# Attention scores of two units at once, from both row halves of TensorE, with one bank for the transposes of probabilities

## The chip, the cores and the metric

One Trainium2 chip, one of its cores. The metric is the time of one execution on the device in microseconds. The kernel before has a median of 737.53 us over three runs (736.52 to 737.72).

## The reference

Eight images of 256 x 256 go through a gray and edge filter, one transformer block with a causal window in the attention, and a mixture of experts. The change touches the attention alone:

```
gray = sum_c w_c x_c;  h = (|scharr_x * gray| + |scharr_y * gray|) / 2       # (8, 256, 256)
t = layernorm(h);  n = layernorm(t) * w + b
Q, K, V = n Wq, n Wk, n Wv        # 16 heads of 16;  Q, K = rope(Q), rope(K)
scores = Q K^T / 4, masked to 0 <= query - key < 125
a = softmax(scores) V
t = t + (a Wo) * ls1;  t = t + mlp(layernorm(t)) * ls2;  h = h + t
out = h + experts(layernorm(h))   # top 4 of 16, and a shared one
```

## The kernel before

The five engines each run an order written out by hand, and wait on semaphores for each other. The first half of the span (up to about 400 us) goes through the images one after the other. One call of `step(i, u, front, tail)` on each engine makes the attention of image i; mixed into it are the front of image i + 1 (`conv`, `norm_turn`, `project_qk`, `project_v`, `turn_qk`) and the tail of image i - 1 (`project_out`, `norm2_turn`). The first step has no tail and the last has no front but the columns of the first hidden layer (`raw_column`) in its place. The middle six have both. Behind them come the hidden layers and the experts, which the change does not touch.

The attention of one image is 12 units, one per slot n of a step. Heads stand in `QKT` in the two row halves of the array: partitions 0 to 63 hold one head of a pair, 64 to 127 the other, and each contraction is 64 rows (each part of a head, high and low, counts). A unit is a group g = n // 3 (half g % 2 of the rows, pairs 4 * (g // 2) and the next three) and a kind k = n % 3: k = 0 is the near unit, 4 pairs with queries and keys 0 to 127; k = 1 and 2 are far units, 2 pairs each, queries 128 to 255 with all 256 keys. Each fills one bank of 512 columns, which begins with the mask, written by a matmul of the identity (`idb`) with the mask in all 128 rows; the scores are added on it.

A unit goes through these hands:

- TensorE, `scores` (L667): mask and scores into bank S[k]; it waits until the exponentials of unit n - 3 have left that bank.
- VectorE, `row_max` (L1357): the negative maximum of each row.
- ScalarE, `exps` (L1030): exponentials into `prob`, two buffers.
- TensorE, `turn_probs` (L688): four transposes of 128 x 128 into TP[n % 2], one of two banks; it waits for the exponentials and for the copy of unit n - 2.
- VectorE, `pT_copy` (L1364): the copy from there to `pT`, which has a half for even and a half for odd groups; it waits for the attend of group g - 2.
- TensorE, `attend` (L695): when a group's three units are copied, 32 matmuls with V and with ones into the one bank O, at four positions of 32 columns; VectorE's `divide` (L1369) divides after two groups.

TensorE's order in a slot n is (L732): scores of n + 2, `turn_probs(n)`, then what is mixed in: the convolution of the next image behind slot 0, the output projection behind slot 2, `norm_turn` ahead of `turn_probs(4)`, attend 0 and the query/key projections behind it, `project_v` behind slot 5, `norm2_turn` and attend 1 behind slot 7, `turn_qk` behind slots 8 to 11 (two each), attend 2 behind slot 10. At the end come scores 0 of the next image, attend 3 and scores 1. VectorE's order in a slot is (L1377): row maximum n + 2, copy n, then the edge sum (slot 0), the first root and norms (1), the residual (2), its statistics (3), rope (4, 5), the second root and norm (4), and the QKT copies (8 to 11); `divide(i, 0)` stands ahead of slot 8 and `divide(i, 1)` between the first two maxima of the next image. ScalarE has the exponentials n + 1 first in slot n. The eight banks are S 0 to 2, TP two, O one, and Fb two, which all that is mixed in shares.

## Time and profile before

| what | value |
|---|---|
| median of three runs | 737.53 us |
| the profiled execution, and its span | 742.54 us, 740.8 us |
| PE busy | 645.6 us (87%) |
| PEld busy (weight loads) | 479.2 us (65%) |
| DVE busy | 478.5 us (65%) |
| ACT busy | 350.5 us (47%) |
| POOL busy | 310.7 us (42%) |
| granted clock of TensorE, mean of the span | 0.957 |
| L692 PE, transposes of probabilities | x384, 63.3 us |
| L683 PE, scores | x256, 53.0 us |
| L1367 DVE, copies to pT | x96, 65.4 us |
| L1361 DVE, row maxima | x96, 64.7 us |

Busy times of one engine are the union of its instructions; matmuls overlap, so one alone lasts longer than the distance to the next (a matmul of L692 has a mean of 288 ns, and four of them with their distances 0.66 us). PE is TensorE, PEld its weight loads, DVE VectorE, ACT ScalarE, POOL GpSimd. In a timeline the bracket at a line's end is the time for which the engine stood before it, and what released it. The clock is the share of 2.4 GHz: 1.00 is that, 0.50 is 1.2 GHz.

### The profile page before, as it was taken

The numbers are of one execution on the slowest core, as the hardware profiler recorded it, in microseconds if no ns is written. First come the engines' busy times: TensorE is split into PE (matmuls) and PEld (weight loads), VectorE is DVE, ScalarE is ACT, GpSimd is POOL, SyncE is SP. The second block draws the span as 40 slices with busy tenths as digits, with TensorE's granted clock in tenths as the row PEclk, the third lists the DMA queues.
The fourth block names the chain that finished last, engine by engine and source line by source line (L and its number), as shares of the span: only waits on it lengthen the run. The fifth ranks groups of instructions, "written<-read, shape, count | busy, mean of one in ns | idle before, by whom it ended". The sixth has DMA issues, their size and how long they took to land.

```text
span 740.8 us, 14047 instructions
## 1 busy us (share of the span) xinstructions
PE 645.6 (87%) x4347; PEld 479.2 (65%) x4347; DVE 478.5 (65%) x1133; ACT 350.5 (47%) x748; POOL 310.7 (42%) x278
## 2 busy tenths in 40 slices
PE   3578899999999999899898989987879999999882
PEld 1254655556556565655566978776668888888772
DVE  2335759588695976859674718576854444438885
ACT  2043525335362443526557567662535555544553
POOL 2370804517144271404336744667621111117773
PEclk9799999999999999999999989998879999999997
DMA  6108080260804306032002003333223555433443
GB/s 188 46 2 276 2 276 2 89 190 2 276 0 160 116 23 211 0 112 72 0 1 94 16 16 114 136 116 141 80 69 111 162 157 157 153 106 89 134 123 112
DMA packets 61757, 76.53 MB, mean 103 GB/s; under 512 B 6872, under 2 KB 54792, under 8 KB 61448
## 3 DMA queue, kind: packets, MB, share of 16 engines
q1 hardware_dynamic: 55560, 59.08, 25.4%
q0 software_dynamic: 6144, 16.79, 6.9%
q8 instruction: 28, 0.46, 0.3%
q14 instruction: 25, 0.20, 0.1%
HBM read 31.75 MB, written 44.04 MB: 102 GB/s over the span
## 4 chain that ended last, share of the span: by engine, by line
PE 50%; DVE 26%; issue 10%; ACT 6%; POOL 4%; DMA 3%; DVEq 0%; SPq 0%; POOLq 0%; ACTq 0%
PE bank L586 21%; PE bank L595 6%; PE bank L712 5%; POOL picked L572 4%; DVE negmax L1361 3%; PE bank L628 3%; PE bank L692 3%; PE bank L599 2%; PE bank L649 2%; PE bank L683 2%; DVE pT L1367 2%; PE bank L896 2%; DVE aoT L1373 2%; DMA picked<-xs,index 2%; DVE root L1274 2%
## 5 line engine op out<-in xcount | busy, mean ns | idle before, releaser
L1036 ACT ACTIVATE prob<-bank,negmax 128x128 f32<-128x128 f32 (+1 forms) x256 | 89.9, 424 | 81.9 <-DVE negmax L1361 81.6
L1367 DVE COPY pT<-bank 128x512 f32<-128x512 f32 x96 | 65.4, 682 | 15.1 <-PE bank L692 15.1
L692 PE MATMUL bank<-idf,prob 128*128 128x128 f32 x384 | 63.3, 288 | 9.9 <-ACT prob L1036 9.4
L1361 DVE TENSOR_REDUCE negmax<-bank 128x2 f32<-128x512 f32 (+1 forms) x96 | 64.7, 680 | 4.6 <-PE bank L683 3.5
L549 POOL DMA_INDIRECT xs<-XR,index x48 | 48.3, 1006 | 30.1 <-DVE index L1540 16.4
L565 POOL DMA_DIRECT2D xs<-tile_y x32 | 17.4, 543 | 99.9 <-issue 99.9
L445 POOL TENSOR_TENSOR qkr<-rcos,rsin 128x512 f32<-128x512 f32 x16 | 20.3, 1270 | 88.7 <-DVE rsin L1327 88.7
L595 PE MATMUL bank<-gray,band 128*128 128x512 f32 x96 | 46.5, 621 | 12.1 <-DVE band L1425 12.1
L692 PEld LDWEIGHTS bank<-idf,prob 128*128 128x128 f32 x384 | 41.1, 142 | 22.7 <-ACT prob L1036 13.2
L572 POOL DMA_INDIRECT picked<-xs,index x48 | 48.7, 1014 | 16.8 <-issue 14.7
L683 PEld LDWEIGHTS bank<-QKT 64*128 64x128 f32 x256 | 35.4, 186 | 30.9 <-issue 30.9
L586 PE MATMUL bank<-XT,W 128*128 128x512 f32 x160 | 54.9, 406 | 0.0
L586 PE MATMUL bank<-W,Xhigh 128*128 x256 | 47.0, 306 | 8.8 <-DVE Xlow L1648 6.8
L465 POOL TENSOR_TENSOR Hb<-Hb,x 128x512 f32 (+1 forms) x8 | 10.3, 1285 | 102.4 <-DVE x L1340 102.3
L683 PE MATMUL bank<-QKT 64*128 64x128 f32 (+1 forms) x256 | 53.0, 307 | 0.0
L649 PE MATMUL bank<-idf,qks 128*128 128x128 f32 x256 | 37.6, 283 | 13.6 <-DVE QKT L1333 8.1
L586 PEld LDWEIGHTS bank<-W,Xhigh 128*128 128x128 f32 x256 | 37.4, 194 | 15.8 <-issue 15.5
L586 PE MATMUL bank<-W,sh_high 128*128 128x256 f32 x160 | 33.3, 307 | 15.4 <-DVE sh_low L1615 15.2
L1288 DVE TENSOR_TENSOR Hb<-edge 128x512 f32 (+1 forms) x8 | 6.4, 795 | 55.2 <-ACT edge L985 55.2
L649 PEld LDWEIGHTS bank<-idf,qks 128*128 128x128 f32 x256 | 29.6, 145 | 18.1 <-issue 10.7
L1655 DVE TENSOR_TENSOR tile_hid<-bank,tile_silu 128x256 f32<-128x256 f32 x32 | 13.6, 424 | 41.9 <-ACT tile_silu L1190 41.9
L586 PEld LDWEIGHTS bank<-W,sh_high 128*128 128x128 f32 x160 | 27.1, 205 | 20.4 <-DVE sh_low L1615 19.9
(196 smaller groups left out, 1724.9 us busy)
## 6 DMA issues: line engine op xcount, KB each, us to landing
xs<-pattern SPq DMA_DIRECT2D x6, 4224.0 KB, 14.8
xt<-xs SPq DMA_DIRECT2D x64, 128.0 KB, 2.1
staged<-in_expertsT SPq DMA_DIRECT2D x17, 384.0 KB, 4.0
xin<-in_x SPq DMA_DIRECT2D x24, 256.0 KB, 6.8
xs<-tile_y POOLq DMA_DIRECT2D x32, 128.0 KB, 2.3
xs<-tile_y SPq DMA_DIRECT2D x32, 128.0 KB, 1.8
result<-Hb SPq DMA_DIRECT2D x16, 128.0 KB, 2.1
xs<-pattern SPq DMA_DIRECT2D x1, 1280.0 KB, 11.0
```

The lines of the kernel that those rows point to most:

```text
L549: pool.indirect_dma_start(out=xs, out_offset=bass.IndirectOffsetOnAxis(ap=index[:, b, t, k:k + 1], axis=0), in_=XR[:, b % 2, t], in_offset ...
L572: pool.indirect_dma_start(out=got[t % GOT][:, k], out_offset=None, in_=xs, in_offset=bass.IndirectOffsetOnAxis(ap=index[:, t // BT, t % BT ...
L586: mm = pe.matmul(dst, left, right, start=(first and n == 0), stop=(last and n == len(steps) - 1))
L595: pe.matmul(Fb[f][:], band[:, f, dx], gray[:, v, :, dx:dx + D], start=(dx == 0), stop=False)
L628: mm = pe.matmul(Fb[1 - t][:], hT[:, c, t * P:t * P + P], wqk[:, c], start=(c == 0), stop=(c == KC - 1))
L649: mm = pe.transpose(Fb[1 - half][:, j * P:j * P + P], qks[:, t, qk, heads].rearrange("p h a d -> p (h a d)").bitcast(F32), idf[:])
L683: mm = pe.matmul(S[k][:, slot * keys:slot * keys + keys], QKT[r, u, 0, pair, 0:P] if k == 0 else QKT[r, u, 0, pair, P:T], QKT[r, u, 1, pai ...
L692: mm = pe.transpose(TP[n % 2][:, q * P:q * P + P], prob[:, n % 2, q * P:q * P + P], idf[:])
L712: mm = pe.matmul(dst, left, src, start=(half == 0 and part == 0 and t == 0), stop=(half == 1 and part == 1 and t == 1), skip_group_check=True)
L1036: a = act.activation(prob[:, n % 2, h * keys:h * keys + keys], S[k][:, h * keys:h * keys + keys], ACT.Exp, bias=negmax[:, u, n, h:h + 1])
L1361: dve.tensor_reduce(negmax[:, u, n, 0:heads], S[k][:].rearrange("p (h k) -> p h k", h=heads), AX.X, ALU.max, negate=True).then_inc(sem["ne ...
L1367: dve.tensor_copy(pT[:, n // 3 % 2, 4 * (n % 3):4 * (n % 3) + 4], TP[n % 2][:].rearrange("p (q k) -> p q k", q=4)).then_inc(sem["pT_copied ...
```

## The change

The units are numbered anew (`unit(n)`): o = n // 6, kind k = n % 6 // 2, half n % 2, so that two neighbours are the same kind of the same pairs in the two row halves. `scores(i, u, d)` makes units 2d and 2d + 1: both masks, and then the score matmuls of the two in turn, one from rows 0 to 63 and one from rows 64 to 127, into two of four banks S[n % 4]. The pair is issued ahead of every even slot's transposes; the wait is for the exponentials up to unit 2d - 3. The fourth S bank is taken from TP, which has one bank left, and `turn_probs(n)` waits for the copy of unit n - 1. In a half of `pT` the three kinds now arrive at every second slot, so attend 0 and 1 stand behind slots 6 and 7, attend 2 behind slot 11 and attend 3 behind the first pair of the next image; each waits for the copy of its last unit (4, 5, 10, 11), and `pT_copy(n)` for the attend that last read that half: copy 6 for attend 0, copy 7 for attend 1. In slot 4 `norm_turn` comes ahead of the scores. The orders of VectorE, ScalarE, GpSimd and SyncE are the same, and so is the number of all instructions that compute.

```diff
--- before.py
+++ after.py
@@ -236,7 +236,7 @@
         table = sb("table", [1, WORDS + TILE_MAX], I32)
 
         bank = [ps(f"bank{n}", [P, 512]) for n in range(8)]
-        S, TP, O, Fb = bank[0:3], bank[3:5], bank[5], bank[6:8]
+        S, TP, O, Fb = bank[0:4], bank[4], bank[5], bank[6:8]
 
         def w(eng, signal, value):
 
@@ -260,6 +260,10 @@
             (b1c[:], b1), (b2[:], b2_rows), (ls2[:], ls2_rows), (gate[:], gateT),
             (earlier[:], before_me))
         route_constants = ((first[:], route), (place_value[:], word_places))
+
+        def unit(n):
+
+            return n // 6, n % 6 // 2, n % 2
 
         def at(n, count):
 
@@ -664,38 +668,43 @@
                     pe.wait_ge(sem["rope_terms"], 6 * (l + 3))
                 turn(Fb[0], xhat).then_inc(sem["x2T_done"], 1)
 
-            def scores(i, u, n):
-                g, k = n // 3, n % 3
-                if n == 0:
+            def scores(i, u, d):
+
+                o, k, _ = unit(2 * d)
+                if d == 0:
                     pe.wait_ge(sem["qkT_act"], 4 * i + 2)
-                if n == 1:
+                if d == 1:
                     pe.wait_ge(sem["qkT_act"], 4 * i + 4)
-                if n == UNITS // 2:
+                if o == 1:
                     pe.wait_ge(sem["qkT_dve"], 4 * i + 4)
-                w(pe, sem["exp_done"], UNITS * i + n - 2)
+                w(pe, sem["exp_done"], UNITS * i + 2 * d - 2)
                 heads = range(4) if k == 0 else range(2 * k - 2, 2 * k)
                 keys = P if k == 0 else 2 * P
                 m = (msk0 if k == 0 else msk1)[:].unsqueeze(1).broadcast_to([P, len(heads), keys])
-                pe.matmul(S[k][:].rearrange("p (h k) -> p h k", k=keys), idb[:], m, start=True, stop=False)
-                r = slice(ROWS * (g % 2), ROWS * (g % 2) + ROWS)
+                both = [S[(2 * d + half) % 4] for half in range(2)]
+                for half in range(2):
+                    pe.matmul(both[half][:].rearrange("p (h k) -> p h k", k=keys), idb[:], m, start=True, stop=False)
                 for slot, j in enumerate(heads):
-                    pair = 4 * (g // 2) + j
-                    mm = pe.matmul(S[k][:, slot * keys:slot * keys + keys],
-                                   QKT[r, u, 0, pair, 0:P] if k == 0 else QKT[r, u, 0, pair, P:T],
-                                   QKT[r, u, 1, pair, 0:keys], start=False, stop=(slot == len(heads) - 1))
-                mm.then_inc(sem["scores_done"], 1)
+                    pair = 4 * o + j
+                    for half in range(2):
+                        r = slice(ROWS * half, ROWS * half + ROWS)
+                        mm = pe.matmul(both[half][:, slot * keys:slot * keys + keys],
+                                       QKT[r, u, 0, pair, 0:P] if k == 0 else QKT[r, u, 0, pair, P:T],
+                                       QKT[r, u, 1, pair, 0:keys], start=False, stop=(slot == len(heads) - 1))
+                        if slot == len(heads) - 1:
+                            mm.then_inc(sem["scores_done"], 1)
 
             def turn_probs(i, n):
                 pe.wait_ge(sem["exp_done"], UNITS * i + n + 1)
-                w(pe, sem["pT_copied"], UNITS * i + n - 1)
+                w(pe, sem["pT_copied"], UNITS * i + n)
                 for q in range(4):
-                    mm = pe.transpose(TP[n % 2][:, q * P:q * P + P], prob[:, n % 2, q * P:q * P + P], idf[:])
+                    mm = pe.transpose(TP[:, q * P:q * P + P], prob[:, n % 2, q * P:q * P + P], idf[:])
                 mm.then_inc(sem["pT_done"], 1)
 
             def attend(i, u, g):
 
                 o, half = g // 2, g % 2
-                pe.wait_ge(sem["pT_copied"], UNITS * i + 3 * g + 3)
+                pe.wait_ge(sem["pT_copied"], UNITS * i + 6 * o + 5 + half)
                 if g == 0:
                     pe.wait_ge(sem["ones_set"], 4)
                     pe.wait_ge(sem["v_ready"], 2 * (i + 1))
@@ -731,13 +740,11 @@
 
             def step(i, u, front, tail):
                 for n in range(UNITS):
-                    if n + 2 < UNITS:
-                        scores(i, u, n + 2)
                     if front and n == 4:
                         norm_turn(i + 1)
+                    if n % 2 == 0 and n + 2 < UNITS:
+                        scores(i, u, n // 2 + 1)
                     turn_probs(i, n)
-                    if n == 4:
-                        attend(i, u, 0)
                     if not front and n in RAW_SLOTS:
                         raw_column(RAW_SLOTS.index(n))
                     if front and n == 0:
@@ -754,13 +761,12 @@
                     if front and n >= 8:
                         turn_qk(i + 1, 2 * (n - 8))
                         turn_qk(i + 1, 2 * (n - 8) + 1)
-                    if n in (7, 10):
-                        attend(i, u, n // 3 - 1)
+                    if n in (6, 7):
+                        attend(i, u, n - 6)
+                attend(i, u, 2)
                 if front:
                     scores(i + 1, 1 - u, 0)
-                attend(i, u, NG - 1)
-                if front:
-                    scores(i + 1, 1 - u, 1)
+                attend(i, u, 3)
 
             pe.wait_ge(sem["band_ready"], 6)
             pe.wait_ge(sem["halo_band_loaded"], 16 * 4)
@@ -773,7 +779,6 @@
             for n in range(8):
                 turn_qk(0, n)
             scores(0, 0, 0)
-            scores(0, 0, 1)
             pe.wait_ge(sem["const_b"], 16 * len(later_constants))
             step(0, 0, True, False)
             with pe.Fori(0, (NIMG - 2) // 2) as j:
@@ -1028,12 +1033,12 @@
                                    scale=norm_wb[:, 2, c:c + 1], bias=norm_wb[:, 3, c:c + 1]).then_inc(sem["h2_ready"], 1)
 
             def exps(i, u, n):
-                k = n % 3
+                _, k, _ = unit(n)
                 heads, keys = (4, P) if k == 0 else (2, 2 * P)
                 act.wait_ge(sem["negmax_ready"], UNITS * i + n + 1)
                 w(act, sem["pT_done"], UNITS * i + n - 1)
                 for h in range(heads):
-                    a = act.activation(prob[:, n % 2, h * keys:h * keys + keys], S[k][:, h * keys:h * keys + keys],
+                    a = act.activation(prob[:, n % 2, h * keys:h * keys + keys], S[n % 4][:, h * keys:h * keys + keys],
                                        ACT.Exp, bias=negmax[:, u, n, h:h + 1])
                 a.then_inc(sem["exp_done"], 1)
 
@@ -1355,16 +1360,16 @@
                                       ALU.subtract, ALU.mult).then_inc(sem["xhat2_ready"], 1)
 
             def row_max(i, u, n):
-                k = n % 3
-                heads = 4 if k == 0 else 2
+                heads = 4 if unit(n)[1] == 0 else 2
                 dve.wait_ge(sem["scores_done"], UNITS * i + n + 1)
-                dve.tensor_reduce(negmax[:, u, n, 0:heads], S[k][:].rearrange("p (h k) -> p h k", h=heads),
+                dve.tensor_reduce(negmax[:, u, n, 0:heads], S[n % 4][:].rearrange("p (h k) -> p h k", h=heads),
                                   AX.X, ALU.max, negate=True).then_inc(sem["negmax_ready"], 1)
 
             def pT_copy(i, n):
                 dve.wait_ge(sem["pT_done"], UNITS * i + n + 1)
-                w(dve, sem["pv_done"], NG * i + n // 3 - 1)
-                dve.tensor_copy(pT[:, n // 3 % 2, 4 * (n % 3):4 * (n % 3) + 4], TP[n % 2][:].rearrange("p (q k) -> p q k", q=4)).then_inc(sem["pT_copied"], 1)
+                o, k, half = unit(n)
+                w(dve, sem["pv_done"], NG * i + 2 * o + half - 1)
+                dve.tensor_copy(pT[:, half, 4 * k:4 * k + 4], TP[:].rearrange("p (q k) -> p q k", q=4)).then_inc(sem["pT_copied"], 1)
 
             def divide(i, o):
```

## Rows read from the trace of the kernel before

**Rows 1.** The page, part 4: the chain that ended last, shares by engine.

```profile
PE 50%; DVE 26%; issue 10%; ACT 6%; POOL 4%; DMA 3%; DVEq 0%; SPq 0%; POOLq 0%; ACTq 0%
```

**Rows 2.** Busy time by stretch: us, PE, PEld, DVE, ACT, POOL, clock, DMA, GB/s.

```profile
140.78:185.13 44.35, 41.32 (x306) 26.04 (x305) 33.83 (x78) 19.49 (x49) 18.14 (x15) 1.00 0.37 117
185.13:229.50 44.37, 41.33 (x306) 26.04 (x305) 33.74 (x78) 19.48 (x49) 18.14 (x15) 1.00 0.36 115
...
361.00:401.00 40.00, 35.72 (x274) 24.64 (x273) 25.81 (x47) 21.74 (x46) 17.07 (x6) 0.96 0.01 2
```

**Rows 3.** Timeline of PE behind a convolution: start us, us, line, out<-in, shapes, count.

```profile
192.53 0.39 PE L679 MATMUL bank<-msk,idb 128*128 128x512 bf16 x1
192.85 0.66 PE L683 MATMUL bank<-QKT 64*128 64x128 f32 x4
193.44 0.66 PE L692 MATMUL bank<-idf,prob 128*128 128x128 f32 x4
193.93 0.38 PE L679 MATMUL bank<-msk,idb 128*128 128x512 bf16 x1
194.24 0.50 PE L683 MATMUL bank<-QKT 64*128 64x256 f32 x2
194.67 0.66 PE L692 MATMUL bank<-idf,prob 128*128 128x128 f32 x4
195.17 1.89 PE L615 MATMUL bank<-wo,aoT 128*128 128x256 f32 x8
```

**Rows 4.** The same timeline of PE, further on in that step.

```profile
199.53 0.66 PE L608 MATMUL bank<-idf,xhat 128*128 128x128 f32 x4 [0.43 <-DVE xhat L1314]
200.99 0.66 PE L692 MATMUL bank<-idf,prob 128*128 128x128 f32 x4 [0.81 <-ACT prob L1036]
201.58 0.86 PE L712 MATMUL bank<-pT,V 128*32 128x256 f32 x16
...
203.02 3.70 PE L628 MATMUL bank<-wqk,hT 128*128 128x512 f32 x8
206.56 0.38 PE L679 MATMUL bank<-msk,idb 128*128 128x512 bf16 x1
...
212.81 0.66 PE L608 MATMUL bank<-idf,xhat 128*128 128x128 f32 x4 [0.33 <-DVE rsin L1327]
```

**Rows 5.** Timeline of DVE in the same step.

```profile
195.90 0.68 DVE L1367 COPY pT<-bank 128x512 f32<-128x512 f32 x1
...
199.39 0.68 DVE L1361 TENSOR_REDUCE negmax<-bank 128x2 f32<-128x512 f32 x1
199.99 0.68 DVE L1367 COPY pT<-bank 128x512 f32<-128x512 f32 x1
...
205.13 0.69 DVE L1324 TENSOR_TENSOR rcos<-bank,cosT 128x512 f32<-128x512 f32 x1 [0.45 <-PE bank L628]
...
215.06 1.75 DVE L1373 RECIPROCAL aoT<-bank 128x256 f32<-128x256 f32 x1
```

**Rows 6.** Timeline of PE, the end of that step.

```profile
221.64 0.63 PE L649 MATMUL bank<-idf,qks 128*128 128x128 f32 x4 [0.94 <-DVE QKT L1333]
...
229.33 2.74 PE L595 MATMUL bank<-gray,band 128*128 128x512 f32 x6
```

**Rows 7.** Timeline of the weight loads: a far and a near unit's.

```profile
206.86 0.29 PEld L683 LDWEIGHTS bank<-QKT 64*128 64x128 f32 x2 [0.64 <-issue]
...
211.06 0.52 PEld L683 LDWEIGHTS bank<-QKT 64*128 64x128 f32 x4 [0.32 <-issue]
```

**Rows 8.** Busy time of PE and granted clock in microseconds of the first step.

```profile
64.00:65.00 1.00, 0.45 (x4) 1.00 1.04 343
65.00:66.00 1.00, 0.66 (x4) 1.00 1.04 342
...
67.00:68.00 1.00, 1.00 (x8) 0.50 0.99 245
```

**Rows 9.** Timeline of PE in the last step.

```profile
367.60 3.35 PE L615 MATMUL bank<-wo,aoT 128*128 128x256 f32 x8
```

## The prediction

> **What bounds the kernel now.** I read four views. First the chain that ended last: TensorE half of it, VectorE a quarter [rows 1]. Then the busy time by stretch: one image is one step of 44.37 us, in which TensorE is busy 41.33 us and VectorE 33.74, and the last step, without a front, is 35.72 of 40.00 [rows 2]. That looks like a kernel that gains whatever TensorE saves. The third view, the two engines' timelines of one step, says where that is not so. After the convolution of the next image (which ends at 192.53, where the mask matmul starts [rows 3]) VectorE has the stage: from 195.90 to 200.6 it runs copy 1, the root, the normalisation, row maximum 4 and copy 2, each behind the last, and from 205.13 to 217 the rope, the second root, maxima, copies and the division without a gap [rows 5]. TensorE waits for it three times: 0.81 us for a probability that hangs on row maximum 4 [rows 4], and 0.94 us for a QKT copy [rows 6], besides a short one [rows 4]. Only from 221.64 to the next convolution at 229.33 [rows 6] is TensorE alone what is late. So a saving on TensorE counts around the convolution and not in the rest, and a wait laid on VectorE counts at once.
>
> **Sizes, as distances between starts.** Mask 0.32, near scores (four matmuls of 128 keys) 0.59, far scores (two of 256) 0.43, four probability transposes 0.50, output projection about 1.73 (0.16 less than its row) [rows 3]; attend 1.44, the two query/key projections 3.54 [rows 4]; row maximum and copy 0.60 each when back to back [rows 5].
>
> **Part 1: pairs from both row halves.** Before, two near units cost 2 x (0.32 + 0.59) = 1.82 and two far units 2 x (0.31 + 0.43) = 1.48. The four weight loads of a near unit take 0.52 us, of which the last is 0.18: one each 0.11 [rows 7]. So of the 0.59 about 3 x 0.11 is load after load, and 0.26 is what stands between the last matmul and the next full-height one; far, 0.12 and 0.31 (two loads in 0.29). In a pair the loads still follow each other, but the second mask streams behind the first (about 0.22, taking 0.1 of its 0.32 as the drain it no longer has) and one tail goes. Near pair: 0.22 + 0.32 + 7 x 0.11 + 0.26 = 1.57; far pair: 0.22 + 0.31 + 3 x 0.12 + 0.31 = 1.20. Saved: 0.25 and 0.28, so 2 x 0.25 + 4 x 0.28 = 1.6 us of TensorE per step, if all of it counted. The bounds: whole overlap of the halves, a pair at one unit plus a mask, 1.13 and 0.96; and no saving, 1.82 and 1.48. No row shows alternating row halves; the nearest for overlap are the 32 narrow attend matmuls in 1.44 us (45 ns each, between 128 and 256 columns) [rows 4], nearest for serial loads the near loads themselves [rows 7]. I take the serial loads, because a near load is as wide in the pair as it is now.
> The Trainium skill (TensorEngine Tiling (Array Packing), Key Properties) has different tiles run weight loads and matmuls in parallel, which would give the first bound; it is the first rival. The same page (PSUM Pressure) keeps two row tiles out of one bank, and that is the price of the four score banks here: the second transpose bank goes.
>
> **Part 2: one bank for the transposes.** Transposes of unit n now wait for copy n-1 instead of n-2. Behind that wait in TensorE's queue stand the projections and the next scores; VectorE's copy n-1 in turn stands behind whatever its slot n-1 has first. Where slots follow closely the transposes (0.66 to the end of the last) fit under the next row maximum (0.60), nearly free. It costs where a slot of VectorE is long:
> - Transposes 2: copy 1 ends at 195.90 + 0.68 = 196.58 [rows 5]. TensorE is there at 194.2 (192.53 + 0.49 for transposes 1, which no longer have scores ahead of them, + 1.20 for the pair). It stands 2.4 us, then transposes and projects until 198.8.
> - Transposes 3: copy 2 ends at 199.99 + 0.68 = 200.67, unmoved. TensorE stands 1.9 us. Behind it in the queue waits the transpose of the normalised input, now 201.2 against 199.53 [rows 4]. Then the near pair to 203.35, transposes 4 to 203.85, and the query/key projection at 203.85 instead of 203.02, though attend 0 (1.44) has left this place. **Loss: 0.83**, handed to the rope on VectorE (205.13 becomes 205.96) and through its full queue to copy 5 (212.3 at its end).
> - Transposes 6: the pair before them is done at 210.8; they start at 212.35.
>
> **Part 3: attend moved.** Units alternate between halves, so a half's six slots of pT are complete later, attend 0 and 1 come at slots 6 and 7, and copies 6 and 7 overwrite what they read: each copy now waits for its attend, which stands behind the transposes just made. On VectorE row maxima, divisions and QKT copies are queued behind.
> - Copy 6 waits for 212.35 + 0.5 + 1.44 = 214.3, with hand-over 214.45: VectorE would have been there at 214.1. **Loss: 0.36.**
> - Transposes 7 start after copy 6 at 215.15, then the transpose of the second norm (0.5), attend 1 until 217.65. Copy 7, ready for at 215.65, starts at 217.75. **Loss: 2.1**, the largest term: the division starts at 218.35 instead of 215.06 [rows 5]: 3.29 in all.
> - From there VectorE's chain has its old length, and the last QKT copy that TensorE needs comes 3.3 later; the tail on TensorE then is transposes and QK transposes until 226.8, attend 2 (1.44), near pair (1.57), attend 3 (1.44), far pair (1.20), transposes 0 (0.50): the convolution at 232.95 instead of 229.33. **+3.6 us per step.** Against the old tail the pairs' savings are in it, and attend 2, which was in VectorE's shade, now stands in the open.
>
> ScalarE's exponentials, the rope on GpSimd and SyncE's loads keep their order and have slack through this; bytes do not change, nor does anything behind the last image, which starts later by the sum.
>
> **Part 4: the clock.** TensorE now stands 2.4 and 1.9 us within 6.5. In the first step of before it was busy 0.45 and 0.66 us in two neighbouring microseconds, and afterwards its granted clock was 0.50, the lower of its levels, 1.2 GHz [rows 8]. The price is in the last step: the output projection 3.35 us instead of 1.89 [rows 3, 9], so some 1.5 to 1.7 for one such fall in dense work, and nearly nothing where TensorE has slack. The middle steps of before had none (clock 1.00 [rows 2]). I expect one fall per step, half of it on the chain: 0.8. Bounds: 0, and two falls wholly on the chain, 3.2.
>
> **Sum, on the profiled execution.** Six intervals between convolutions (the last reaches into the last step) x 3.6 = 21.7. First interval, with no second norm and no projection: 0.8 + 2.1 less the 0.5 of that transpose, 2.5 with rounding up for the slow clock that is there already. Start: the first unit's scores come with the second's, 0.5. Last step: the wait of transposes 7 (0.7) and of transposes 9 behind the division (1.0), 0.2 for the rest: 1.9; the raw columns cover the others. That is 26.6; with the clock 6 x 0.8 = 4.8 it is 31.4. The profiled execution took 742.54 us (span 740.8, 1.7 around it), 0.7% over the median 737.53; nothing in the sum scales with that difference, so I add 31.4 to the median: **768.9 us** (the profiled one would be some 774, its span 772).
>
> **The rivals.**
> 1. The halves overlap whole (pairs 1.13 and 0.96). On the chain are one near pair ahead of the projection, one near and one far pair in the tail: 0.44 + 0.44 + 0.24 = 1.1 per step, 8 us with the ends: **761**. For it: the attend row. Against: loads at 0.11 in a row of the same width. 18%.
> 2. The clock holds at 1.00: 26.6 alone, **764**. Against: the rows of the first and last step. 14%.
> 3. Two falls per step, all on the chain: 26.6 + 6 x 3.2 = 45.8, at most **783**; more likely 778. 10%.
> 4. Alternating halves drain the array at each change: each of the 7 changes of a near pair costs 0.15 (the tail 0.26 less 0.11), of a far pair's 3 about 0.19: + 2 x 1.05 + 0.57 = 2.7 per step on the chain, 16 us: **785**. No row shows a change of half. 5%.
> 5. Faster: TensorE's order is the bound after all, and VectorE's slots give way. Place: the copies ahead of transposes 2, 3, 6 and 7. If they land before TensorE arrives there, a step falls by the saved 1.6 us, 8 x 1.6 = 13: **724**. It decides where the waits added to one step come to less than 1.6 us in place of 5.2 (3.6 + 1.6). For it: TensorE is 93% busy. Against: copies 1 and 2 have their times in the trace, 196.58 and 200.67, and nothing in the change moves them. 5%, of which 1% stops within 0.2%.
>
> **How the numbers follow.** My forecast has the remaining 48% (762 to 776 by itself). The range runs from rival 1 with a clock that holds (756) to rival 3's bound (784), leaving out rival 5, most of rival 4 and a little beside. About 0.2% is what a measurement of this kernel can tell from no change: faster 4%, same 1%, slower 95%.
>
> **What would show it.** In a middle step: transposes of unit 2 and 3 idle for about 2.4 and 1.9 us with the pT copy as releaser; copy 7 idle about 2 us with attend as releaser; the step 47.9 us plus the clock's share; TensorE busy about 39.7 us of it at full clock; a near pair 1.57 and a far pair 1.20 from mask to next start; the lower clock within 3 us of copies 1 and 2. It is wrong if pairs are far below 1.1, or if a step is under 44.4 us.

## The result, and the profile after

The kernel after took 772.09 us (median of 4 runs, 769.03 to 774.6) against 737.62 us before (4 runs, 736.52 to 743.4): ratio 1.0466, interval 1.0424 to 1.0508. That is 34.5 us slower; 31.4 had been forecast.

The page of the kernel after: its head, part 1, the first line of part 4 (the chain), and two groups of part 5.

```profile
span 767.3 us, 14056 instructions
PE 631.0 (82%) x4347; PEld 472.3 (62%) x4347; DVE 480.7 (63%) x1133; ACT 352.0 (46%) x748; POOL 310.9 (41%) x278
...
PE 51%; DVE 24%; issue 9%; ACT 5%; POOL 5%; DMA 3%; SPq 2%; DVEq 0%; POOLq 0%; ACTq 0%
...
L701 PE MATMUL bank<-idf,prob 128*128 128x128 f32 x384 | 66.1, 299 | 63.3 <-DVE pT L1372 62.1
...
L1372 DVE COPY pT<-bank 128x512 f32<-128x512 f32 x96 | 65.7, 684 | 30.2 <-PE bank L721 25.3
```

The shares of the chain hardly moved [rows 1]. The idle ahead of the probability transposes did: it was 9.9 us in the kernel before,

```profile
L692 PE MATMUL bank<-idf,prob 128*128 128x128 f32 x384 | 63.3, 288 | 9.9 <-ACT prob L1036 9.4
```

and is 63.3 us now, 62.1 of it put down to the pT copy; and the copies themselves idle 25.3 us for the attend that reads what they overwrite. This profiled execution took 769.03 us in all. Its span is only 26.5 us above that of before, because the profiled execution of before lay 0.7% above its median and this one 0.4% under. The working below goes by the two profiled executions.

The other 8 us lie between executions. One place where executions differ can be read from the traces of all the kernels below: what stands behind the last output projection, the hidden layers and the experts, is the same work in every kernel here, yet it takes from 332.7 to 339.9 us. Two executions of one and the same kernel (the best version of the experiments), from the last output projection to the end (columns as in [rows 2]):

```profile
384.60:723.60 339.00, 295.24 (x1879) 258.99 (x1879) 203.36 (x519) 181.66 (x338) 156.81 (x158) 0.94 0.36 114
383.43:716.80 333.37, 290.76 (x1879) 255.39 (x1879) 200.63 (x519) 181.79 (x338) 157.62 (x158) 0.96 0.36 116
```

The granted clock is higher in the shorter one, 0.96 against 0.94. The two profiled executions compared here, before and after, both have the long form (339.3 and 339.65 us), so 26.15 of their 26.5 us lie ahead of it. Whether the median execution of before has the short form, which would account for some 6 of the 8 us, no trace here shows. For the experiments it means that some 6 us of a difference between whole times can come from work that nobody changed; the steps are the surer measure.

A middle step of after and its last one, by stretch (the same columns):

```profile
192.30:239.97 47.67, 39.95 (x306) 25.72 (x305) 33.91 (x78) 19.66 (x49) 18.15 (x15) 0.93 0.33 107
...
382.81:427.65 44.84, 33.41 (x267) 22.70 (x265) 26.69 (x47) 22.77 (x46) 17.81 (x7) 0.92 0.01 2
```

A step is 3.3 us longer than before while TensorE is busy 1.4 us less in it, some of that at half the clock. The last row is the last step, from its first transposes to its output projection. The same stretch of the kernel before is 5.3 us shorter:

```profile
361.99:401.50 39.51, 34.73 (x270) 24.17 (x270) 25.22 (x47) 22.07 (x45) 17.57 (x7) 0.95 0.01 2
```

The next fence is TensorE's timeline of the step that begins at 192.30 (start, length, engine, line, operation; idle before and its releaser in brackets):

```profile
188.26 0.61 PE L686 MATMUL bank<-msk,idb 128*128 128x512 bf16 x2
188.80 0.66 PE L691 MATMUL bank<-QKT 64*128 64x128 f32 x8
189.39 0.86 PE L721 MATMUL bank<-pT,V 128*32 128x256 f32 x16
...
199.85 0.66 PE L701 MATMUL bank<-idf,prob 128*128 128x128 f32 x4
...
204.05 1.09 PE L701 MATMUL bank<-idf,prob 128*128 128x128 f32 x4 [2.67 <-DVE pT L1372]
204.93 3.62 PE L619 MATMUL bank<-wo,aoT 128*128 128x256 f32 x8
...
208.34 0.97 PE L701 MATMUL bank<-idf,prob 128*128 128x128 f32 x4
...
211.20 3.60 PE L632 MATMUL bank<-wqk,hT 128*128 128x512 f32 x8
...
219.71 0.63 PE L701 MATMUL bank<-idf,prob 128*128 128x128 f32 x4 [1.88 <-DVE pT L1372]
...
239.97 2.74 PE L599 MATMUL bank<-gray,band 128*128 128x512 f32 x6
```

A near pair takes 1.13 us from its mask to the next start (188.26 to 189.39), and its eight score matmuls take the 0.59 that four took before [rows 3]. Their eight weight loads take the 0.52 that four took [rows 7]:

```profile
188.80 0.52 PEld L691 LDWEIGHTS bank<-QKT 64*128 64x128 f32 x8 [0.42 <-issue]
```

Transposes 2 stand 2.67 us. They and the projection behind them run at half the clock (3.62 instead of 1.89 us), so TensorE reaches transposes 3 only at 208.34, 0.35 us after copy 2 has landed, and does not wait there. TensorE by stretch, alone (busy, granted clock, DMA share, GB/s):

```profile
192.30:202.30 10.00, 9.08 (x32) 1.00 0.67 224
202.30:209.10 6.80, 5.05 (x16) 0.50 1.01 311
209.10:239.97 30.87, 25.82 (x260) 1.00 0.07 25
```

One fall to 0.50 (1.2 GHz) per step, in the place of the first long wait. VectorE at the end of the same step:

```profile
221.84 0.69 DVE L1372 COPY pT<-bank 128x512 f32<-128x512 f32 x1 [0.42 <-PE bank L721]
...
225.25 0.69 DVE L1372 COPY pT<-bank 128x512 f32<-128x512 f32 x1 [2.12 <-PE bank L721]
225.85 1.75 DVE L1378 RECIPROCAL aoT<-bank 128x256 f32<-128x256 f32 x1
```

Copies 6 and 7 wait 0.42 and 2.12 us for attend 0 and 1, and the division stands behind copy 7.

### The profile page after: what moved, and what is told of

It is laid out like the page before. It is cut to its first block, busy times and chain, and to the rows that moved or that the text cites. A ratio compares the mean times of both kernels' runs of the same rounds, so it can differ in the third digit from the quotient of the medians.

```text
span 767.3 us, 14056 instructions
## 1 busy us (share of the span) xinstructions
PE 631.0 (82%) x4347; PEld 472.3 (62%) x4347; DVE 480.7 (63%) x1133; ACT 352.0 (46%) x748; POOL 310.9 (41%) x278
## 4 chain that ended last, share of the span: by engine, by line
PE 51%; DVE 24%; issue 9%; ACT 5%; POOL 5%; DMA 3%; SPq 2%; DVEq 0%; POOLq 0%; ACTq 0%
PE bank L590 18%; PE bank L721 6%; PE bank L599 6%; PE bank L701 5%; POOL picked L576 4%; DVE pT L1372 4%; PE bank L619 3%; PE bank L632 3%; PE bank L603 2%; PE bank L653 2%; DVE aoT L1378 2%; PE bank L691 2%; DMA picked<-xs,index 2%; DVE negmax L1365 2%; PE bank L686 2%
## 5 line engine op out<-in xcount | busy, mean ns | idle before, releaser
L701 PE MATMUL bank<-idf,prob 128*128 128x128 f32 x384 | 66.1, 299 | 63.3 <-DVE pT L1372 62.1
L701 PEld LDWEIGHTS bank<-idf,prob 128*128 128x128 f32 x384 | 45.4, 151 | 84.9 <-issue 69.1
L1372 DVE COPY pT<-bank 128x512 f32<-128x512 f32 x96 | 65.7, 684 | 30.2 <-PE bank L721 25.3
L455 POOL TENSOR_TENSOR qks<-qkr,qks 128x512 fp32r<-128x512 f32 x32 | 40.2, 1282 | 5.3 <-ACT qks L1015 5.3
L1293 DVE TENSOR_TENSOR Hb<-edge 128x512 f32 (+1 forms) x8 | 6.6, 820 | 51.8 <-ACT edge L990 51.8
L590 PE MATMUL bank<-w2high,G 128*128 128x256 f32 x128 | 37.5, 293 | 0.0
L590 PE MATMUL bank<-w2low,G 128*128 128x256 f32 x128 | 36.9, 288 | 0.0
```

What stands on the lines that cost most here:

```text
L455: pool.tensor_tensor(qks[:, t, qk, :, low], qkr[:, t, qk].unsqueeze(2).broadcast_to([P, HEADS, 2, HD]), qks[:, t, qk, :, high].bitcast(F32 ...
L590: mm = pe.matmul(dst, left, right, start=(first and n == 0), stop=(last and n == len(steps) - 1))
L701: mm = pe.transpose(TP[:, q * P:q * P + P], prob[:, n % 2, q * P:q * P + P], idf[:])
L1372: dve.tensor_copy(pT[:, half, 4 * k:4 * k + 4], TP[:].rearrange("p (q k) -> p q k", q=4)).then_inc(sem["pT_copied"], 1)
```

## Experiments

They ask what the single transpose bank and the wait of the copies for the attends cost, what the overlap of a pair needs, what the clock costs, and whether the pairs can be had without the price. Every kernel here gives all outputs. A step, below, is the time from one first convolution matmul to the next.

**One transpose bank alone.** The kernel before, with nothing but the second bank taken away.

```diff
-                w(pe, sem["pT_copied"], UNITS * i + n - 1)
+                w(pe, sem["pT_copied"], UNITS * i + n)
...
-                    mm = pe.transpose(TP[n % 2][:, ...
+                    mm = pe.transpose(TP[0][:, ...
```

> The kernel before with the one transpose bank alone: unit order, single scores and places of attend are those of before. If the single bank's waits for the copies are what costs (my theory), a middle step grows from 44.35 us to some 47.3 to 48, with transposes 2, 3 and 6 waiting for a copy by 1.9, 0.8 or more and 1.5 to 2.5 us, and the whole takes 758 to 766 us: about as much as the changed kernel loses against before, and more than half of it. If the moved attends and the alternating halves are the cause, a step stays within 0.5 us of 44.35 and the whole within 740 us.

Measured: 770.37 us, ratio 1.0407 (1.0346 to 1.0468). A middle step of it:

```profile
194.89:242.70 47.81, 42.26 (x307) 27.16 (x306) 33.91 (x78) 19.57 (x49) 18.15 (x15) 0.96 0.33 107
```

and three of its waits, in TensorE's timeline:

```profile
206.64 1.09 PE L692 MATMUL bank<-idf,prob 128*128 128x128 f32 x4 [1.98 <-DVE pT L1367]
...
223.39 0.63 PE L692 MATMUL bank<-idf,prob 128*128 128x128 f32 x4 [1.31 <-DVE pT L1367]
...
225.84 0.63 PE L692 MATMUL bank<-idf,prob 128*128 128x128 f32 x4 [1.02 <-DVE pT L1367]
```

The step of 47.81 is what was expected of my theory, the whole came higher than that (770 against 758 to 766). The waits fell a little otherwise: transposes 2 stand 1.98 us and transposes 6 and 7 stand 1.31 and 1.02, but transposes 3, of which 0.8 was expected, don't wait; the clock falls in this step too (0.96). The bank alone makes the step as long as the whole change does. That in the whole change the pairs' savings pay about for what the moved attends cost follows from this by subtraction; no run has the moved attends alone.

**The halves in sequence.** The kernel after, each pair's four lower matmuls written ahead of its four upper ones; masks, banks and waits unchanged.

```diff
-                for slot, j in enumerate(heads):
...
-                    for half in range(2):
+                for half in range(2):
+                    for slot, j in enumerate(heads):
...
```

> The changed kernel with one thing undone: in a pair the matmuls of the upper row half come all behind those of the lower, in place of in turn. If taking turns between row halves is what lets them overlap, the 8 near score matmuls go from 0.59 us (changed kernel) to about 1.0 to 1.2, the 4 far ones from 0.43 to 0.7 to 0.86, a step grows by 1.0 to 1.3 us (two near pairs and one far pair stand on the chain) and the whole by 6 to 9 us, to some 779. If the weight loads of different halves overlap in any order, nothing changes (772).

Measured: 771.28 us, ratio 1.0434 (1.0388 to 1.0481). Its near pair, in TensorE's timeline:

```profile
191.43 0.60 PE L686 MATMUL bank<-msk,idb 128*128 128x512 bf16 x2
191.97 0.67 PE L691 MATMUL bank<-QKT 64*128 64x128 f32 x8
192.57 0.86 PE L721 MATMUL bank<-pT,V 128*32 128x256 f32 x16
```

and the weight loads of the same pair:

```profile
191.97 0.53 PEld L691 LDWEIGHTS bank<-QKT 64*128 64x128 f32 x8 [0.42 <-issue]
```

The first supposition, that the turns between halves make the overlap, fell: eight matmuls still take 0.60 us and their eight loads 0.53, as long as four of one half alone [rows 3, 7]. The two halves run beside each other however they are written, as long as nothing of full height stands between them. The profile doesn't name the rows that a matmul uses, so that the upper half's first runs beside the lower half's first is inferred from the lengths, not seen.

**The mask between the halves.** The kernel after, each half's mask put ahead of its own scores.

```diff
                 for half in range(2):
                     pe.matmul(both[half]..., idb[:], m, start=True, stop=False)
-                for slot, j in enumerate(heads):
...
-                    for half in range(2):
...
+                    for slot, j in enumerate(heads):
...
```

> The changed kernel with the second unit's mask, a matmul of all 128 rows, put between the two units' scores (mask, scores of the lower half, mask, scores of the upper half). With the halves one behind the other and both masks ahead, eight near score matmuls had still taken 0.60 us. If what lets the halves overlap is that no full-height matmul stands between them, a near pair now takes 1.82 us and a far one 1.48, a step grows by about 1.1 us (to 48.8) and the whole by 6 to 9, to 778 to 781. If the halves overlap over the mask too, nothing changes (772).

Measured: 785.48 us, ratio 1.0632 (1.0532 to 1.0732). One near pair of it:

```profile
148.02 0.39 PE L686 MATMUL bank<-msk,idb 128*128 128x512 bf16 x1
148.34 0.66 PE L690 MATMUL bank<-QKT 64*128 64x128 f32 x4
148.93 0.39 PE L686 MATMUL bank<-msk,idb 128*128 128x512 bf16 x1
149.25 0.66 PE L690 MATMUL bank<-QKT 64*128 64x128 f32 x4
149.84 0.86 PE L719 MATMUL bank<-pT,V 128*32 128x256 f32 x16
```

1.82 us for the pair, the no-saving bound of the prediction to the hundredth. With the halves in sequence and both masks ahead the same eight matmuls had overlapped, so it is the one full-height matmul between the halves that ends the overlap. The whole rose by 13.4 us over after, where 6 to 9 had been expected; its steps were 49.0 to 51.8 us long (the first interval 52.7) at a granted clock of 0.90 to 0.97. How much of this excess is the clock's was not taken apart.

**A second pT buffer for two of the four halves.** It takes from copies 6 and 7 their wait for attend 0 and 1.

```diff
+            pT_more = sb("pT_more", [P, 2, 12, P], until=phase)
...
+                            held = pT if o == 0 else pT_more
...
-                w(dve, sem["pv_done"], NG * i + 2 * o + half - 1)
-                dve.tensor_copy(pT[:, half, 4 * k:4 * k + 4], ...
+                w(dve, sem["pv_done"], NG * i + 2 * o + half - 3)
+                dve.tensor_copy((pT if o == 0 else pT_more)[:, half, 4 * k:4 * k + 4], ...
```

> The changed kernel with a second pT buffer for units 6 to 11, so that copies 6 and 7 no longer wait for attend 0 and 1 (0.42 and 2.12 us in the changed kernel). If the whole wait were the buffer's price, a step falls by 2.5 us and the whole by 17 us, to 755. My theory: the division waits for attend 1 all the same, and attend 1 stands behind transposes 7; copy 7 slips in front of the division (0.6) and transposes 7 come earlier by some 0.7, so a step falls by 1.3 to 1.4 us and the whole by 8 to 10, to 762 to 764.

Measured: 758.64 us, ratio 1.0248 (1.0184 to 1.0312). The division of a step that begins at 236.55:

```profile
268.43 1.76 DVE L1380 RECIPROCAL aoT<-bank 128x256 f32<-128x256 f32 x1 [1.21 <-PE bank L723]
```

It starts 31.88 us into the step instead of 33.55 (225.85 less 192.30), but not all of that is the buffer's. In this step the low clock lasted less long, and the query/key projection already starts 0.56 us earlier (18.34 us into the step instead of 18.90). From there to the division it is 13.54 us instead of 14.65: **1.1 us** of the 2.46 forecast for the waits of copies 6 and 7 come back, and the other middle steps give the same, but for one with a second fall of the clock. What is late next is the attend itself, for which the division now waits 1.21 us. 1.3 to 1.4 us a step had been expected. The middle steps were 46.01 to 48.25 us long, as the clock fell. The whole fell by 13.4 us, the profiled span by 9.1 (767.3 to 758.2), where 8 to 10 had been expected.

**What the clock costs.** Idle-bank matmuls whose result nobody reads, laid into the waits of transposes 2 (ten) in the first kernel, and of transposes 2, 3 and 6 (ten, six, seven) in the second. All real work is kept.

```diff
+            def fill(i, count, into):
+                pe.wait_ge(sem["abs_ready"], 2 * (i + 2))
...
+                for _ in range(count):
+                    pe.matmul(into, idb[:], msk1 ..., start=True, stop=True)
...
+                    if front and n == 2:
+                        fill(i, 10, Fb[0])
                     turn_probs(i, n)
```

> The changed kernel with ten matmuls of the identity with the mask (about 0.22 us each, results unused) into an idle bank ahead of transposes 2, where TensorE stands 2.7 us in every step with a front. If the clock's fall behind that wait costs what I put it at (0.8 us a step), the granted clock of the middle steps goes from 0.93 to 1.00, the output projection from 3.4 to 1.75 us, a step falls by 0.5 to 0.8 us and the whole by 3 to 6, to 766 to 769. If the low clock lies in VectorE's shade, the time stays at 772; if the fall comes anyway, later in the step, too.

> The run with a filled wait held the clock in only two of five middle steps: those took 47.10 and 47.23 us, while in the others the lower clock came at transposes 6 and attend 0 and they took 48.4 to 48.7. Here the waits ahead of transposes 2, 3 and 6 are all filled (10, 6 and 7 matmuls of the identity with the mask, results unused). If the lower clock's price is what stands between 47.1 and the rest, every middle step takes 47.0 to 47.3 us at a clock of 1.00, and the whole falls to 764 to 768. If something other than the clock made those steps long, they stay spread from 47.1 to 48.7.

Measured: 769.83 us, ratio 1.0417 (1.037 to 1.0465), and 762.36 us, ratio 1.0318 (1.0259 to 1.0376). Steps of the first:

```profile
146.51:193.61 47.10, 39.94 (x317) 24.66 (x315) 33.91 (x78) 19.68 (x49) 18.15 (x15) 1.00 0.34 110
193.61:242.01 48.40, 41.22 (x317) 25.15 (x315) 33.80 (x78) 19.68 (x49) 18.16 (x15) 0.96 0.33 106
```

and one of the second:

```profile
195.41:242.54 47.13, 42.84 (x329) 25.84 (x328) 33.81 (x78) 19.68 (x49) 18.17 (x15) 1.00 0.33 109
```

With only the first wait filled the fall moves in three of the five middle steps to the wait of transposes 6, where it costs more (48.40) than it did where it was (47.67); where it does not come the step is 47.10. With all three filled every middle step is 47.10 to 47.22 at clock 1.00. So the clock costs 0.55 us a step of after, and 47.12 is what the waits alone make of the step: 2.76 above before. The whole gained 9.7 us (762.36, under the 764 to 768 expected; the first kernel's 769.83 is a little over its 766 to 769), but that is not the steps. They gave 2.4 us in all, and a longer first interval (49.45 instead of 46.97) and a later start took it back: the last output projection of the second kernel starts at 428.33, in after at 427.65. Its profiled span is 6.3 us shorter because the unchanged work behind had the short form (332.67 us).

**The pairs with two transpose banks.** The pair is moved behind the transposes of its slot, so that three score banks do, and the fifth is a second transpose bank again.

```diff
-        S, TP, O, Fb = bank[0:4], bank[4], bank[5], bank[6:8]
+        S, TP, O, Fb = bank[0:3], bank[3:5], bank[5], bank[6:8]
...
-                w(pe, sem["exp_done"], UNITS * i + 2 * d - 2)
+                w(pe, sem["exp_done"], UNITS * i + 2 * d - 1)
...
-                w(pe, sem["pT_copied"], UNITS * i + n)
+                w(pe, sem["pT_copied"], UNITS * i + n - 1)
...
+                    turn_probs(i, n)
                     if n % 2 == 0 and n + 2 < UNITS:
                         scores(i, u, n // 2 + 1)
-                    turn_probs(i, n)
```

> The changed kernel with two transpose banks again and three score banks: the pair is made behind transposes n in place of ahead of them, when the exponentials that free its second bank are there anyway. Units, attends and VectorE's order stay as changed. If the single transpose bank is what costs, the waits of transposes 2, 3 and 6 for a copy go, a middle step takes 43.9 to 45.3 us (before: 44.35) and the whole comes back to 735 to 746. If the moved attends cost of themselves (waits of copies 6 and 7), the step keeps 46 us and the whole 750 or more.

Measured: 751.28 us, ratio 1.0184 (1.0126 to 1.0241). Its usual middle step (four of five; the fifth, with a longer fall of the clock, took 48.05):

```profile
190.00:235.05 45.05, 39.91 (x306) 24.92 (x305) 33.63 (x78) 19.51 (x49) 18.05 (x15) 0.96 0.35 114
```

The second bank, with the pair moved so that it can be had, is worth 2.6 us a step. The step is where the bank as cause had put it (43.9 to 45.3), the whole is not (735 to 746). In the whole it is 21 us, 18.5 between the profiled spans, of which 13.8 lie ahead of the last output projection; the rest is the unchanged work behind, 334.91 us here. Of the 0.7 us that the step still has above 44.36, 0.2 stand ahead of the division (30.29 us into the step, before 30.09) and 0.5 behind it, where attend 2 stands in the open and transposes 0 of the next image wait for their exponentials:

```profile
233.60 0.66 PE L701 MATMUL bank<-idf,prob 128*128 128x128 f32 x4 [0.60 <-ACT prob L1041]
```

So the order of the tail is what is left; that it is the attends' place is an argument from these rows and not a run of its own.

**Attends 0 and 1 one slot earlier, and the next image's first pair ahead of the last attends.**

```diff
-                    if n in (6, 7):
-                        attend(i, u, n - 6)
+                    if n in (5, 6):
+                        attend(i, u, n - 5)
...
+                    if front and n == UNITS - 2:
+                        scores(i + 1, 1 - u, 0)
                 attend(i, u, 2)
-                if front:
-                    scores(i + 1, 1 - u, 0)
                 attend(i, u, 3)
```

VectorE takes both row maxima of that pair ahead of its last division.

> The same with two places changed besides: attend 0 and 1 go a slot earlier (behind slots 5 and 6, their copies are there), and pair 0 of the next image goes from the tail to slot 10, where TensorE waits for VectorE; both of its maxima come ahead of the last division. If the tail from the last QK transposes to the convolution is TensorE's alone, a pair (1.13 us) and the wait for the exponentials leave it: a middle step takes 42.3 to 43.5 us, less if the clock holds behind the convolution, and the whole 722 to 732, below the kernel before. If VectorE's queue sets the step there too, it gains under 0.5 us a step.

Measured: 726.22 us, ratio 0.984 (0.9787 to 0.9892), as expected. A middle step:

```profile
183.63:226.27 42.64, 39.72 (x307) 24.94 (x305) 33.58 (x78) 19.52 (x49) 18.08 (x15) 0.96 0.37 120
```

So the same pairs, with other banks and another order, make the kernel faster than before. The last output projection starts 9.9 us earlier than before (391.59 instead of 401.50). The two moves, of the attends and of the pair, were made together, and no run tells them apart.

One interval of the six was 45.74; the others lay between 42.64 and 42.84.

**Transposes 1 ahead of the convolution as well,** with exponential 2, row maximum 3 and copy 1, so that VectorE's run behind the convolution is shorter by one copy; and the same with eight fills ahead of the transpose of the normalised input.

```diff
+                    if front and n == 0:
+                        turn_probs(i, 1)
...
                     if front and n == 4:
+                        fill(i, 8)
                         norm_turn(i + 1)
```

> The kernel with three score banks and the early pair, and besides: transposes 1, exponentials 2, row maximum 3 and copy 1 go ahead of the convolution or under it, where VectorE stands 6 us, in place of between the edge sum and the normalisation that TensorE waits for. If that stretch of VectorE is the chain behind the convolution, it shortens by 1.2 us and the tail ahead of the convolution grows by 0.5 us of transposes: a middle step falls by 0.6 to 0.8 us against the early pair's, the whole by 3 to 6, to 720 to 723. If TensorE's waits there are set by something else, nothing is gained or 3 us are lost.

> The same with eight matmuls of the identity with the mask (results unused) ahead of the transposes of the normalised input, where TensorE would stand some 2 us. If the clock falls in that hole and its price reaches the query/key projection, the step falls by another 0.3 to 1 us and the whole by 2 to 6 against the one without, to 716 to 720. If the low clock lies in VectorE's shade, no change; if the eight last longer than the hole, a loss of up to 0.5 us a step.

Measured: 736.22 us, ratio 0.9968 (0.9923 to 1.0014) without the fills, a miss, and 723.52 us, ratio 0.9771 (0.9681 to 0.986) with them, a little above the 716 to 720 expected. Two neighbouring steps without fills:

```profile
186.02:228.01 41.99, 37.88 (x306) 24.02 (x305) 33.69 (x78) 19.48 (x49) 18.09 (x15) 1.00 0.38 122
228.01:272.78 44.77, 41.00 (x306) 25.50 (x305) 33.94 (x78) 19.49 (x49) 18.20 (x15) 0.92 0.35 114
```

TensorE ahead of the query/key projections, in the shorter step and in the longer one:

```profile
199.53 0.66 PE L612 MATMUL bank<-idf,xhat 128*128 128x128 f32 x4 [2.08 <-DVE xhat L1324]
...
241.50 0.66 PE L612 MATMUL bank<-idf,xhat 128*128 128x128 f32 x4 [2.06 <-DVE xhat L1324]
...
245.15 6.41 PE L632 MATMUL bank<-wqk,hT 128*128 128x512 f32 x8
```

and at the same place of a step with fills:

```profile
192.53 1.89 PE L744 MATMUL bank<-msk,idb 128*128 128x512 bf16 x8
...
197.85 3.70 PE L632 MATMUL bank<-wqk,hT 128*128 128x512 f32 x8
```

The order is worth 0.65 us a step (42.64 to 41.99), but the wait of 2.06 us that it leaves is followed by a fall of the clock in four of the five middle steps (44.6 to 44.9 us; the first interval, with a longer wait and a fall, took 44.1), and there the query/key projections, on the chain, take 6.41 us instead of 3.70. The short step has the same wait, 2.08 us, and its clock stays at 1.00, so the length of the wait alone doesn't decide. Eight fills in that wait, whose result nobody reads, give 42.0 to 42.1 us in every middle step.

**The same without overlap,** by a mask between the halves as before, everything else kept.

> The fastest version so far (723.5 us, middle steps of 42.00 us at a clock of 1.00) with the second unit's mask put between the two units' scores again, which in the changed kernel took the overlap of the halves away. What is the overlap worth once the waits are gone? On the chain stand one near pair ahead of the projection (0.69 us) and one far pair ahead of the convolution (0.52): if that is right, a middle step grows by 1.2 us to 43.2 and the whole by 7 to 9, to 731 to 733, still below the kernel before. If the better order alone is what gains, the step stays at 42.0; if the overlap is all of it, the step goes back to 44.3 and the whole to 738.

Measured: 742.27 us, ratio 1.0085 (1.0051 to 1.0118). A middle step:

```profile
185.44:229.38 43.94, 42.74 (x315) 26.98 (x314) 33.86 (x78) 19.51 (x49) 18.09 (x15) 1.00 0.36 116
```

The overlap is worth 1.94 us a step (43.94 less 42.00), in an order where TensorE is 97% busy (the fills counted). 1.2 had been expected. Ahead of the query/key projections it is 0.70, as expected of one near pair; behind them it is 1.24 instead of 0.52, which was not taken apart. The whole missed too (742.27 against 731 to 733). The step shown is 0.4 under that of before, and so is its execution under the median of before, at 734.82 us; but it is the fastest of eight. The others took 740.0 to 747.3, their steps are in no trace, and why they are longer stayed open. By the median the better order without the overlap gains nothing on before.

**The best version again:** 721.24 us (718.48 to 721.7) against 737.19 before, ratio 0.9775 (0.9742 to 0.9808).

> The fastest version once more, in five rounds beside the kernel before, to narrow its interval (0.968 to 0.986): a ratio of 0.975 to 0.982 is expected, middle steps of 42.0 us.

It beats the kernel before by 2.2% and the changed one by 6.6% (these two medians were not taken side by side).

## Why the prediction was right or wrong, point by point

The forecast was 31.4 us slower, 34.5 was measured, and the direction rested on the right waits. Not all of its steps held. With the step of after laid on that of before (7.33 us later), the starts compare so. The forecast has the clock as a term of its own, so the fair comparison is the last column: the kernel with all three waits filled, where the clock holds, its step laid on that of before by its convolution.

| event, in the times of before | forecast | measured | measured, clock held |
|---|---|---|---|
| transposes 2 | 196.6 | 196.72 | 196.72 |
| query/key projection | 203.85 | 203.87 | 203.32 |
| transposes 6 | 212.35 | 212.38 | 211.84 |
| transposes 7 | 215.15 | 215.35 | 214.81 |
| division behind copy 7 | 218.35 | 218.52 | 217.99 |
| next convolution | 232.95 | 232.64 | 232.10 |

- **What bounds the kernel** held: VectorE's run behind the convolution decides. The single bank alone gave a step as long as the whole change's (47.81).
- **Part 1, the pairs: wrong in mechanism.** I let the weight loads of both halves follow each other at 0.11 us and took 1.57 and 1.20. Measured were 1.13 and 0.97: the first bound, whole overlap, which was rival 1 at 18%. The step that failed is "the serial loads, because a near load is as wide in the pair as it is now": the eight loads of a pair take 0.52 us, what four take. With the clock held the forecast step is 0.84 too high (47.97 against 47.13), where rival 1 has 1.1: by the table 0.36 of it has come up by the division and the rest in the tail. The Trainium skill (TensorEngine Tiling (Array Packing), Key Properties) has the tiles load and multiply in parallel; the trace agrees, 0.59 us for eight as for four.
- **Part 2, one bank: right for transposes 2; for the projection and transposes 6 to 0.1 us only by luck.** The wait of transposes 3 is there when the clock holds: 1.73 us with the first wait filled, for 1.9 forecast. In after it is not, as the low clock stretches transposes 2 and the output projection over that time. The slow work lasts beyond the wait and makes the query/key projection 0.55 later (203.87 instead of 203.32), and the overlap of the near pair ahead of it, which the sum did not have, makes it 0.44 earlier. Two errors cancel there: the loss that I had at 0.83 is 0.30 with the clock held and 0.85 with the fall.
- **Part 3, the attends: right.** 0.42 for 0.36, 2.12 for 2.1. With the buffer doubled 1.1 of these 2.5 came back, as the division then waits for the attend itself.
- **Part 4, the clock: one fall per step, in the place forecast.** I had 0.8 for it; without the falls the step is 47.12, so they cost 0.55. The half "on the chain" was a guess. The sign that TensorE would be busy 39.7 us of a step at full clock seems met by 39.95, but that is at 0.93. With the clock held it is some 37.4 (42.84 less the 5.47 of the fills): the overlap takes off more than I had, and the slow clock puts it back.
- **The step:** forecast 3.6 and 0.8, 4.4; measured 2.76 for the waits and 0.55 for the clock, 3.31 in the step shown (47.67 less 44.36 between the convolutions at 184.97 and 229.33) and 3.26 in the mean of the six (19.6 in all).
- **The ends: the last step was mis-sized.** I had 1.9 and it was 5.3. There copy 0 stands behind the division with no convolution to cover it, and transposes 1 wait for it; others wait too:

```profile
386.12 0.67 PE L701 MATMUL bank<-idf,prob 128*128 128x128 f32 x4 [2.66 <-DVE pT L1372]
...
403.07 0.63 PE L701 MATMUL bank<-idf,prob 128*128 128x128 f32 x4 [2.75 <-DVE pT L1372]
...
409.05 0.63 PE L701 MATMUL bank<-idf,prob 128*128 128x128 f32 x4 [0.98 <-DVE pT L1372]
```

They are transposes 1, 6 and 7. I had followed transposes 7 and 9 there and neither transposes 1, which stand 2.66 us, nor transposes 6, which stand 2.75. The first interval and the start had 2.5 and 0.5; they were 1.8 and -0.6.

Sum of the measured parts: -0.6 + 1.8 + 19.6 + 5.3 = 26.1, the 26.5 between the spans. Forecast 31.4: the steps 6.9 too high, the last step 3.4 too low, the first interval and the start 1.8 too high, 5.3 in all. That the median came at +34.5 and not at +26.5 is the difference between the two profiled executions and their medians. So the closeness of 768.9 to 772.1 is partly luck: part 1 and the clock were too high, the last step too low, and 8 us lie between executions, which no step of the sum has.

Of the rivals, 1 was right in its mechanism (its 23.4 us compare with the 26.5 between the spans; it misses the last step's 3.4); 2 (clock holds) and 3 (two falls) were not, one fall came; 4 (drain at each turn) is excluded by the pair of 1.13 and by the halves in sequence; 5 (faster) did not come since copies 1 and 2 have their times, as the prediction had it.

## What to carry to other kernels

Before taking a buffer away to make room for a cheaper producer, find the longest run of the engine that empties it: the price is the sum of the stalls there, and the bank alone cost here as much as the whole change. Take the price with the clock held as well as free, for a fall of the clock can hide another error of the sum, as it did here. The saving itself can be had if the order is moved first: pairs behind the transposes (three score banks), their first one ahead of the last attends. After any reordering look for waits like those here (1.9 to 2.7 us) ahead of dense work, for what follows may run at half the clock; matmuls into an idle bank, whose result nobody reads, were cheaper there than the fall. And read a gain from the steps before the whole time: here the whole moved by 6 us on work that nobody had touched.

## What the runs showed of the hardware that was not expected

- Two matmuls of 64 rows in the two halves of the array run wholly beside each other, weight loads and all: 8 in 0.59 us, as 4. The order in which they are written does not matter (0.60 in sequence), but a single full-height matmul between the halves ends it: 1.13 becomes 1.82.
- A wait of 2.06 us in a step that is otherwise dense was followed by the lower clock in four of five middle steps; in the fifth the same wait, 2.08 us, was not. The fall cost 2.7 us of 42 where the work behind it was on the chain, but 0.55 of 47.7 where most of it lay in VectorE's shade. Filling that one wait gave 42.0 to 42.1 in every middle step.
- A fall that is prevented in one wait can come in the next and cost more there: 48.40 instead of 47.67.
- The same work behind the last output projection took 339.00 us in one execution of a kernel and 333.37 in another of the same kernel, at a granted clock of 0.94 and 0.96.
